# A gated cross-attention block with a routed feed-forward layer: the last group's softmax sums inverted as a whole 128x512 bank

## What was changed

In the last group (WIDE) the steps "sums", "denT" and "denB" are replaced by four "recip" pieces, in which VectorE inverts 128 columns of ps_d each, and the following product takes the gate tanh(g_xattn) as its scalar. The subtraction that makes the low part of head 1's q goes from GpSimd to VectorE. WARM goes from 22 to 18; of FILLS, 20 instead of 13 lie within the list's 94 slots and are run, 15 instead of 8 of them in slots 0 to 21. The positions of most other pieces are changed too. The lines by which TensorE chooses a free bank for a dummy are adapted.

```diff
--- before.py
+++ after.py
@@ -55,25 +55,26 @@
 SHIFT = 5
 PRESUM = 1
 
-TAILS = ((0, 2, 1, 3, 8, 10, 5, 8, 12, 14, 16, 17, 20, 21),
-         (2, 0, 2, 0, 6, 7, 4, 9, 10, 12, 16, 19, 29, 32),
-         (1, 3, 2, 5, 13, 15, 5, 6, 11, 17, 19, 26, 33, 35),
-         (0, 0, 0, 2, 9, 12, 0, 5, 9, 16, 17, 21, 22, 22))
-VALS_AT = (3, 22, 51, 64)
-STAT_AT = (2, 10, 30)
-PREP_AT = (3, 25, 32)
-STACKS = (53, 1, 2, 6)
-SMALL = 31
-BIAS = 35
-ZERO = 88
-DERIVE = 90
-SPLITS = (56, 56, 57, 58, 79, 82)
-UP_FILL = (91, 93, 84, 88)
-WARM = 22
-FILLS = (20, 38, 0, 30, 7, 13, 1, 53, 16, 4, 57, 2, 121, 66, 104, 175, 135, 218, 203, 241, 179, 276)
+WIDE = (G - 1,)
+TAILS = ((0, 1, 2, 1, 8, 11, 5, 6, 11, 13, 16, 17, 20, 22),
+         (2, 0, 2, 3, 6, 8, 6, 9, 10, 12, 16, 19, 31, 33),
+         (2, 5, 3, 5, 12, 16, 4, 6, 11, 15, 23, 27, 34, 37),
+         (0, 1, 0, 1, 9, 11, 3, 3, 7, 11, 11, 15, 20, 21, 22))
+VALS_AT = (6, 22, 46, 64)
+STAT_AT = (1, 10, 30)
+PREP_AT = (4, 25, 34)
+STACKS = (67, 1, 2, 6)
+SMALL = 32
+BIAS = 38
+ZERO = 89
+DERIVE = 92
+SPLITS = (56, 57, 57, 57, 72, 81)
+UP_FILL = (91, 92, 89, 82)
+WARM = 18
+FILLS = (17, 36, 2, 37, 14, 9, 1, 74, 21, 2, 54, 3, 4, 69, 12, 10, 8, 0, 17, 15, 189, 244)
 ROWS_AT = (4, 4)
 SMALL_LD = 8
-SUP_LD = 7
+SUP_LD = 6
 EXP_LD = 16
 
 
@@ -89,7 +90,8 @@
     def tail(g):
 
         return [("den", g, 0), ("value", g, 0), ("den", g, 1), ("value", g, 1), ("value", g, 2), ("value", g, 3)] + \
-            [(step, g) for step in ("sums", "denT", "denB", "resid", "stat2", "scale2", "norm2", "low2")]
+            ([("recip", g, c) for c in range(NC)] if g in WIDE else [(step, g) for step in ("sums", "denT", "denB")]) + \
+            [(step, g) for step in ("resid", "stat2", "scale2", "norm2", "low2")]
 
     slots = [[] for _ in range(NH * NC + 30)]
     for h in range(NH):
@@ -293,7 +295,7 @@
         wb_full, wb_rdy = sem("wb_full"), sem("wb_rdy")
         o_full, o_rdy, stored = sem("o_full"), sem("o_rdy"), sem("stored")
         N_SMALL = 10
-        N_ENGINE = [6] + [2] * (HG - 1)
+        N_ENGINE = [6, 3, 2, 2]
         N_DMA = [0] + [3] * (HG - 1)
 
         def exp_raw(e):
@@ -473,14 +475,14 @@
                         pool.wait_ge(qh_rdy, g + 1)
                         gp.tensor_tensor(to[:, QL, :], normed(g)[:], to[:, QH, :].bitcast(F32), ALU.subtract).then_inc(q_rdy, 1)
                         before = (q_rdy, g)
-                elif kind == "stack" and piece[1] > 0:
+                elif kind == "stack" and piece[1] > 1:
                     j = piece[1]
                     rows = slice(HR * j, HR * j + HR)
                     pool.wait_ge(*before)
                     pool.wait_ge(qh_rdy, 1)
                     gp.tensor_tensor(qst[0][HR:2 * HR, j, :], qn[rows, :], prep[0][rows, QH, :].bitcast(F32), ALU.subtract)\
                         .then_inc(low_rdy, 1)
-                    pool.wait_ge(low_rdy, j)
+                    pool.wait_ge(low_rdy, j - 1)
                 elif kind == "presum":
 
                     h, c = piece[1:]
@@ -564,7 +566,8 @@
                     else:
                         if g == 2:
                             act.wait_ge(stk0[0], N_ENGINE[0])
-                            act.wait_ge(low_rdy, HG - 1)
+                            act.wait_ge(stk0[1], N_ENGINE[1])
+                            act.wait_ge(low_rdy, HG - 2)
                         elif g == 3:
                             act.wait_ge(q_rdy, 2)
                         act.wait_ge(ln1_nb, g)
@@ -702,6 +705,10 @@
                     dve.wait_ge(stk0[0], N_ENGINE[0] - 2)
                     v.tensor_tensor(qst[0][HR:2 * HR, 0, :], qn[0:HR, :], qst[0][0:HR, 0, :].bitcast(F32), ALU.subtract)\
                         .then_inc(stk0[0], 1)
+                elif kind == "stack" and piece[1] == 1:
+                    dve.wait_ge(qh_rdy, 1)
+                    v.tensor_tensor(qst[0][HR:2 * HR, 1, :], qn[HR:2 * HR, :], prep[0][HR:2 * HR, QH, :].bitcast(F32),
+                                    ALU.subtract).then_inc(stk0[1], 1)
                 elif kind == "score":
                     h, c = piece[1:]
                     dve.wait_ge(s_full, h * NC + c + 1)
@@ -716,12 +723,27 @@
                     if piece[1] > 0:
                         dve.wait_ge(m_full, misc[("denB", piece[1] - 1)][0] + 1)
                     v.reciprocal(rden[:], sums[:, :, :, 0]).then_inc(m_free[b], 1)
+                elif kind == "recip":
+                    g, c = piece[1:]
+                    at = slice(c * P, (c + 1) * P)
+                    if c == 0:
+                        dve.wait_ge(pd_done, g + 1)
+                        dve.wait_ge(m_full, misc[("denT", g - 1)][0] + 1)
+                    ins = v.reciprocal(dsb[:, at], ps_d[:, at])
+                    if c == NC - 1:
+                        ins.then_inc(d_free, 1)
                 elif kind == "resid":
                     g = piece[1]
-                    _n, b, u = misc[("denB", g)]
                     dve.wait_ge(pv_done, g + 1)
-                    dve.wait_ge(m_free[b], u + 1)
-                    v.tensor_tensor(rb[:], ps_v[:], rb[:], ALU.mult).then_inc(y_done, 1)
+                    if g in WIDE:
+                        dve.wait_ge(d_free, g + 1)
+                        dve.wait_ge(x2_rdy, g)
+                        v.scalar_tensor_tensor(out=rb[:], in0=ps_v[:], scalar=tg[:, 0:1], in1=dsb[:],
+                                               op0=ALU.mult, op1=ALU.mult).then_inc(y_done, 1)
+                    else:
+                        _n, b, u = misc[("denB", g)]
+                        dve.wait_ge(m_free[b], u + 1)
+                        v.tensor_tensor(rb[:], ps_v[:], rb[:], ALU.mult).then_inc(y_done, 1)
                     if g == G - 1:
                         dve.wait_ge(y_done, G)
                         v.tensor_tensor(xa[:, g, :], rb[:], xa[:, g, :], ALU.add).then_inc(x2_rdy, 1)
@@ -848,16 +870,18 @@
             for _ in range(WARM):
                 turn(ps_v)
             pe.wait_ge(consts, 1)
-            dens = vals = 0
+            dens = vals = frees = resids = 0
             for piece in seq:
                 kind = piece[0]
+                frees += kind == "sums" or piece[0] == "recip" and piece[2] == NC - 1
+                resids += kind == "resid"
                 dens += kind == "den"
                 vals += kind == "value"
                 if kind == "fill":
-                    if dens % 2 == 0:
+                    if dens == 2 * frees:
                         wait(pe, d_free, dens // 2)
                         turn(ps_d)
-                    elif vals % NC == 0:
+                    elif vals == NC * resids:
                         wait(pe, y_done, vals // NC)
                         turn(ps_v)
                 if kind == "vals":
@@ -873,7 +897,7 @@
                     g, j = h // HG, h % HG
                     if g == 0 and c == 0:
                         pe.wait_ge(stk0[j], N_ENGINE[j])
-                        wait(pe, low_rdy, j)
+                        wait(pe, low_rdy, j - 1)
                         wait(pe, stk_dma[j], 16 * N_DMA[j])
                     elif c == 0:
                         pe.wait_ge(stk[h], 96)
```

## What the kernel has to compute

```python
def xattn(q, k, v):                       # per sequence: 8 heads of 32 rows x 512
    qk = einsum('bdm,bdn->bmn', qh, kh) / sqrt(32)
    return einsum('bmn,bcn->bcm', softmax(qk, -1), vh)
x = x + tanh(g_xattn) * xattn(layernorm(x), ctx, ctx)
f = layernorm(x)                          # then 6 routed experts and 2 shared ones
w = softmax(top6(f @ Wg + bg))            # routing weights
routed = sum_n w[n] * ((silu(f @ Wgate[n] + bgate[n]) * (f @ Wup[n] + bup[n])) @ Wdown[n] + bdown[n])
shared = silu(f @ Ws_up + bs_up) @ Ws_down + bs_down
x = x + tanh(g_ffn) * (routed + shared)
```

## The kernel as it stood

| what | before |
|---|---|
| device time, median of 3 | 229.07 us (228.27 to 229.85) |
| profiled execution, device time | 227.77 us |
| its span, slowest core | 225.9 us |
| granted clock, mean of each core | 0.977 to 0.985 |
| TensorE busy | 216.9 us, 96% |
| VectorE, ScalarE, GpSimd busy | 110.4, 114.9, 141.3 us |
| dummy matmul into ps_d | median 0.391 us, longest 0.650 us |

### Its profile

One profiled execution on the slowest core, in us unless ns is written; L12 is line 12 of the kernel. 1 busy time (PEld: TensorE's weight loads), 2 busy tenths in 40 slices (PEclk: granted clock), 3 DMA queues, 4 the chain that ended last, 5 costly groups with the idle time before them and its releaser, 6 DMA issues. The chain is left out here.

```text
span 225.9 us, 3440 instructions; the slowest of 8 cores (223.9 to 225.9 us)
## 1 busy us (share of the span) xinstructions
PE 216.9 (96%) x1202; PEld 150.4 (67%) x1202; DVE 110.4 (49%) x205; ACT 114.9 (51%) x200; POOL 141.3 (63%) x134
## 2 busy tenths in 40 slices
PE   7979999999999999999998999999999999999993
PEld 3346643454563553887786888888888888888882
DVE  3677655685777613542963665124224314304404
ACT  4987887985799993536532433333333333333000
POOL 5488757885769997406568398665665665566110
PEclk9985799999999999999999999999999999999999
DMA  6456483434438006999990000000000000000004
GB/s 120 125 182 177 93 252 64 107 75 108 107 99 259 34 3 154 249 268 344 286 266 19 1 3 0 0 0 0 3 0 0 0 3 0 0 0 1 3 0 186
DMA packets 15577, 20.28 MB, mean 90 GB/s; under 512 B 2684, under 2 KB 8856, under 8 KB 15560
## 3 DMA queue, kind: packets, MB, share of 16 engines
q1 hardware_dynamic: 15560, 20.06, 32.1%
HBM read 13.68 MB, written 1.05 MB: 65 GB/s over the span
## 5 line engine op out<-in xcount | busy, mean ns | idle before, releaser
L710 DVE TENSOR_REDUCE negmax<-ps_s 128x1 fp32r<-128x512 f32 x64 | 42.1, 686 | 19.0 <-PE ps_s L881 18.7
L514 POOL TENSOR_TENSOR arena<-probs,arena 128x512 fp32r<-128x512 f32 x30 | 39.2, 1311 | 15.2 <-ACT arena L638 15.2
L638 ACT ACTIVATE arena<-probs 128x512 fp32r<-128x512 f32 x30 | 18.9, 632 | 54.5 <-PE ps_t L823 19.8
L600 ACT ACTIVATE probs<-ps_t 128x512 f32<-128x512 f32 x64 | 36.4, 596 | 11.0 <-PE ps_t L902 10.4
L519 POOL TENSOR_TENSOR arena<-hv,arena 128x512 fp32r<-128x512 f32 x16 | 21.0, 1311 | 25.6 <-DVE arena L808 25.6
L881 PE MATMUL ps_s<-arena 96*128 96x512 f32 x64 | 32.9, 515 | 1.1 <-DVE negmax L710 0.7
L902 PE MATMUL ps_t<-arena 97*128 97x512 f32 x64 | 28.8, 453 | 1.4 <-ACT arena L592 0.9
L492 POOL TENSOR_TENSOR sdn_raw<-probs 128x512 f32<-128x512 f32 x16 | 20.4, 1278 | 7.4 <-ACT probs L600 5.2
L881 PEld LDWEIGHTS ps_s<-arena 96*128 96x128 f32 x64 | 13.4, 209 | 16.6 <-DVE negmax L710 10.7
L821 PE MATMUL ps_t<-xt,arena 128*128 128x512 f32 (+1 forms) x64 | 23.6, 368 | 0.5 <-ACT hv L657 0.5
L821 PE MATMUL ps_s<-xt,arena 128*128 128x512 f32 (+1 forms) x64 | 23.4, 365 | 0.1
(11 more groups left out here) (165 smaller groups left out, 405.7 us busy)
## 6 DMA issues: line engine op xcount, KB each, us to landing
arena<-arena SPq DMA_DIRECT2D x81, 64.0 KB, 2.0
probs<-in_L_ffn_Wgate SPq DMA_DIRECT2D x5, 512.0 KB, 10.2
probs<-in_L_ffn_Wup SPq DMA_DIRECT2D x5, 512.0 KB, 11.2
probs<-in_L_ffn_Wdown SPq DMA_DIRECT2D x5, 512.0 KB, 11.3
xa<-in_x SPq DMA_DIRECT2D x4, 256.0 KB, 4.3
ct<-in_ctx SPq DMA_DIRECT2D x4, 256.0 KB, 4.5
sup_raw<-in_L_ffn_Ws_up SPq DMA_DIRECT2D x1, 1024.0 KB, 6.8
sdn_raw<-in_L_ffn_Ws_down SPq DMA_DIRECT2D x1, 1024.0 KB, 10.9
```

Source lines behind the costliest of these rows:

```text
L514: gp.tensor_tensor(shaped(w_slot(u)[:, 1, :], src), src, shaped(w_slot(u)[:, 0, :], src).bitcast(F32), ALU.subtract).then_inc(wlo_rdy, 1)
L600: nc.scalar.activation(probs[:, g % 2, h % HG, c, :], ps_t[c % 2][:], ACT.Exp).then_inc(t_free, 1)
L638: nc.scalar.activation(shaped(w_slot(u)[:, 0, :], src), src, ACT.Copy).then_inc(whi_rdy, 1)
L710: v.tensor_reduce(negmax[:, h % 2, c:c + 1], ps_s[c % 2][:], axis=AX.X, op=ALU.max, negate=True)\
```

## Forecast, written ahead of the run

TensorE was taken to bound the tail, and at half clock the early heads, where at full clock ScalarE is full. About -2 us early and -0.4 in the tail gave 226.7 us, range 223.8 to 230.2.

## Measured

The edit cost 1.4% of the run time.

The changed kernel is slower: 231.82 us, median of 4 executions (230.43 to 233.31), beside 228.67 us for the kernel before; the ratio is 1.0143 with a 95% interval of 1.0080 to 1.0207. The four executions form two pairs, 230.43 and 230.44 us, and 233.20 and 233.31; the profiled one is the last of these, with a span of 231.5, and of the faster pair no trace is kept.

What follows compares the result with a forecast made beforehand.

Steps and rivals of the forecast that it cites:

- The larger term is early: 1.5 to 3 us: Early heads, about 15 to 25 us: a kept-up clock shortens the half-clock stretch, saving 1.5 to 3 us; a little over half likely.
- Its first half: Slots 0 to 21: 15 dummies instead of 8, and GpSimd freed of a 1.3 us subtraction, keep the clock up.
- The ten microseconds of the prediction: Early heads, from about 15 to 25 us: granted clock 0.50, though not all of it shrinks like 20 to 22 us.
- The tail: Last group: transposes and broadcast matmuls leave TensorE, VectorE inverts instead; 0 to -1 us, entered as -0.4.
- TensorE's saving: Last group: up to 1.7 us of TensorE work removed, less overlap about 1.3, mostly turning into a wait.
- The reciprocals: Last group: VectorE inverts 128x512 in four pieces, an estimated 3.4 us at about 6.5 ns an element.
- the prediction's two points: Two measured reciprocals behind the inversion's estimate: 16 elements in 0.26 us and 4 in 0.18.
- The strongest way to slower: Early heads: clock falls anyway, seven more 0.43 us dummies in full TensorE add 2.5 us, 231.5 us; over 1% slower: 0.13.

## Review

### Why the prediction was wrong

It said 226.7 us (223.8 to 230.2), with faster the likeliest; the time was 231.82, 1.4% slower than the kernel before.

**The main cause was not in the sum.** A core whose TensorE waits for a head's operand copies loses time and then clock, and the time is that of the slowest core. In the profiled execution core 5 waited 2.84 us at head 6, its granted clock was 0.50, the lower level of 1.2 GHz, for 6.8 us after it, and it ended 5.8 us behind the best core. The copies were late because the change also issues the 1 MB load of the shared up weights one head earlier, ahead of head 6's operand copies in SyncE's one queue. The diff showed the line; the prediction gave it no term. On all eight cores the last of these copies landed 3.9 to 6.4 us after its issue, and 1.2 to 1.5 us after the load; in the kernel before, with the load behind them, it landed 1.5 us after its issue. The Trainium skill, "DMA: Bandwidth & Descriptors", section "Queues, rings and completion order", says that on each DMA engine descriptors are consumed in ring order; the trace agrees, as the copies landed right behind the load on every core. In the kernel before, that one number alone took the time from 228.08 to 232.59 us or more in three of four executions (228.72 in the fourth). In the changed kernel with the load ahead of head 12's copies, no core ran at half clock after 20 us, and the time was 229.80 instead of 231.82.

**Putting the load back is not enough.** With it ahead of head 7's copies again the changed kernel took 231.03 us. One core of the profiled execution then waited 1.73 us for head 8's copies, which SyncE had issued 1.1 us later than on any other core, and ran at half clock for 6.8 us. The changed order is also ready for that head 0.9 us sooner (41.6 against 42.5 us, median of the cores); the kernel before waited there too, 0.99 us on one core, and kept its clock. So the load's place and the order of the pieces act together, and either alone costs about what both do (the load 4.9 us by the medians, the order 3.0, both 3.2). With the load at the same place in both kernels, the changed one was 1.1 us faster (ahead of head 6), 3.0 slower (head 7), 1.2 faster (head 12) and 1.7 slower (behind all copies). There is little slack in SyncE's list: on every core of both kernels it issues from 15 to 47 us without a pause of 0.15 us, a head's six copies taking 3.7 us and the ten small loads ahead of head 8's copies 3.9 to 5.3.

**"The larger term is early: 1.5 to 3 us" failed.** It was entered as -2 us, and head 3 ended at 30.5 us instead of 30.2 on the median core. Its first half held: the stretch at half clock shrank from 6.8 to 10.3 us to 3.4 to 6.8 us on seven cores, and core 3 had none there; whether the added dummies did it was not tried by themselves. (The ten microseconds of the prediction were the longest case: six of eight cores had 6.8.) The gain did not arrive. The low part that VectorE took over from GpSimd, and the statistics beside it, stand ahead of the second block's maximum; TensorE waits 1.83 us, and head 0 ends 1.2 us later, so that head 3 ends at 30.6 us as before (core 0). With the low part back on GpSimd, head 3 ended about 0.8 us sooner, but six of eight cores then waited for copies. The prediction priced the stretch by how full ScalarE could be, and did not ask whether VectorE and the copies could follow.

**The tail** was priced at -0.4 us and cost +0.2 to +0.4: the stretch from the last probabilities to the last low part grew from 13.8 to 14.0 us on core 0 and to 14.3 on most others. TensorE's saving did turn into a wait (0.94 us), as the prediction had it. The reciprocals were estimated at 3.4 us and took 3.53, in part by luck: the line through the prediction's two points gives 1.0 us a piece, 4.0 for four, and 3.4 left out its fixed part.

**The strongest way to slower** was named wrongly: the dummies were to fill TensorE at half clock. The early stretch at half clock got shorter instead. Its sum is off too, as seven dummies of 0.43 us are 3.0 us and not 2.5.

**What stays open.** With the load ahead of head 12's copies the changed kernel is still slower than the kernel before as it was: 229.80 beside 228.41 us. With the load behind all copies the changed order is 0.8 us behind by the end of head 11 (69.0 against 68.2 us, median cores of one execution each, with overlapping ranges), some 0.3 us is the tail, and the load at head 12 may cost the rest. Which of the moved positions makes the 0.8 was not tried, nor why the load took 9.9 us to land on one core and 7.3 to 8.3 on the others, nor another place for the ten small loads, nor whether dummies in slots 22 to 35, where the changed kernel has none and the kernel before had one, would have held the clock through the wait.

### What to carry to other kernels

A large load in a queue that also carries small copies on the critical path is placed by what stands behind it, and its price is read from the slowest core, not the median one. Before counting time that one stage may win, read what feeds the next: if copies only just come in time there, running ahead of them makes a wait, and a wait of TensorE can cost its clock as well. In a diff of refitted positions each changed number wants a line in the sum, the issue of transfers first of all.

### What the runs showed of the hardware

In the changed kernel a wait of TensorE of 2.84 us on core 5 was followed by 6.8 us at half clock, and one of 1.82 us on core 3 by 3.4; with the load one head later, a wait of 1.73 us was followed by 6.8. With the load at head 12, waits of 1.49 and 0.96 us on one core left the clock at 1.00, so the length of the wait alone does not set the price. At half clock TensorE's rows are full and everything behind it is slow (ScalarE 1.93 of 4.00 us). So the wait cost core 5 about twice its own length: 5.7 us against core 7 for a wait 2.6 us longer. The Trainium skill, "TensorE: Matmul & The Clock Gate", Part 1, says that "the default state is throttled, and activity releases the throttle"; the trace agrees, as the clock is back at 1.00 after a stretch in which TensorE was busy 4.00 of 4.00 us.

In these kernels VectorE's reciprocal of 128 elements a row took 0.88 us in a pair of 1.77, of 16 elements 0.26. SyncE's issue of a copy takes 0.6 us as a rule, and now and then more: two took 3.20 us on one core behind the load (28.05 us, load ahead of head 7). The load is not shown to be the reason, as with it moved to head 12 seven of eight cores still have one issue of 1.0 to 1.5 us between 28 and 31 us.
